# A two-layer graph kernel: the similarity phase turned so that a batch has its own 64 rows, and its small products on 64x64 tiles

## Chip, cores and metric

One NeuronCore of a Trainium2 chip runs the whole kernel. The metric is the device time of one launch in microseconds (us), the median of three runs for the kernel before.

## What is computed

`x` holds 128 batches of 64 nodes with 512 features each, and `adj` is a 64x64 matrix of zeros and ones with a full diagonal. Layer 0 mixes the nodes of a batch and normalises the rows. Layer 1 projects each row with two weight matrices, makes two 64x64 similarity matrices per batch (cosine and distance), masks them with `adj`, makes their rows sum to one, blends them, and applies the blend to the values:

```python
x = layernorm(x + einsum('bnf,nm->bmf', x, adj * adj) + bias)
h = x
z_l, z_g, v = h @ W_lang.T, h @ W_grav.T, h @ W_V.T
zn  = z_l / norm(z_l)
A_l = relu(zn @ zn^T) * not_eye
d2  = max(sq_i + sq_j - 2 z_g @ z_g^T, 0)
A_g = exp(-d2 / (2 sigma^2)) * not_eye
K   = w_l * rowsum1(A_l * adj) + (1 - w_l) * rowsum1(A_g * adj)
out = layernorm(h + (K @ v) @ W_O.T)
```

## The kernel before, in words

The program is written engine by engine, each with its own list of steps and hand-written semaphore waits, so the order on an engine is the order of the code. The work is cut into 16 groups of 8 batches (`GB`), 512 rows (`ROWS`) each, four tiles ("pairs" `p`) of 128 rows. `iteration(g)` on each engine is one turn of a software pipeline; turns 1 to 12 are a loop, the first and the last three are written out. One turn works on three groups at once: the next group's layer 0 (`mix`, then `y`, `h`), this group's projections and similarity matrices, and the previous group's last product (`attend`) and output normalisation. Products take float16 operands in high and low parts, three products for one.

TensorE's order in a turn before the change, with the lines of the profile:

- `mix(nxt, 0)` (L462), 64x64 tiles; `project` 0 to 2 (L503), 128x128; `diagonal_blocks(g, 0)` (L515), 64x64; `mix(nxt, 1)`; `project` 4 to 6. Before `project(g, 0)` TensorE waits for `ht_hi` and `ht_lo`, the transposed `h` of this group, which SyncE's queue brings by eight transposing DMAs (L363) in the turn before. Before the last product of `project(g, 2)` it waits for `ht_turn` (L382, L383), and for `relu_ready`, since `project` overwrites the bank `ps_t`.
- `kernel_t(before)` (L619): sixteen 64-column products turn the previous group's kernel matrix, held as `ks_hi` and `ks_lo`.
- `diagonal_blocks(g, 1)` (L515), then `attend_gate` (L631), a one-column product that carries the waits of `attend` (L650, 64x64 tiles).
- `values(g, 0)` (L545), 128x64 tiles in pairs: two products with outputs on partitions 0 to 63 and 64 to 127 run side by side.
- `gram(g)` (L559): for each batch the stationary operand is its 128 projected rows `p_hi`/`p_lo` (both sides, "lang" on partitions 0 to 63 of the output and "grav" on 64 to 127), and 64 columns of `ht` are moved past it, twelve products a batch, 96 in all, into `ps_t`.
- `values(g, 1..3)`, `third_norm` (L468, one column), `spread` (L589: a 128x128 float32 product of 512 columns that puts the inverse norms on every row), `symmetrise` (L598 and L600: sixteen float32 products of 64 columns, 128x64 tiles, that add the transposed square), then the next turn's `mix`.

Beside it run, for the similarity phase: ScalarE's `t_copy` (L818), `rectify` (L822, 64 partitions x 512), `exponent` (L828, 64 x 512), `ks_high` (L832), `kt_high` (L836); VectorE's `diagonals`, `squared_norms`, `shifted` (L1079), `diagonal_matrices` (L1084), `similarities` (L1091), `gravities` (L1096), row sums, `scale_rows` (L1125), `rows_low` (L1129), `kt_low` (L1060); and GpSimd's `t_diagonal` (L1496) and `inverse_norm` (L1502). VectorE's `residual` (L1135) waits for `attend`; `norm_rows` (L1045) makes the next group's `h` behind it, ScalarE's `h_high` (L801) its float16 part, and SyncE's transposes start from that. ScalarE's `x_squares` (L786) needs an `x_in` load that SyncE issues behind the store of the previous output, which waits for ScalarE's `normalise` (L853).

```python
            def turn(g):
                if g is not groups[0]:
                    sp.wait_ge(proj_done, g.prev().count(12, 8))
...
                    sp.dma_start(ht_turn[GR, part, :, :], part_t[g.parity][L, 1:4, :]).then_inc(ht_turned, 16)
```

Of the kernel before, what the change touches and what calls it, by code (L numbers as in the profile page):

```python
# [29 lines left out]
P = 128  # L30
# [28 lines left out]
def resnorm_graph_kernel(nc, x, adj, bias, w_lang, w_grav, w_v, w_o, gate, log_sigma, out):  # L59
# [20 lines left out]
    with ctx:  # L80
# [77 lines left out]
        w_spread = sb("w_spread", [P, P])  # L158
        eye2 = sb("eye2", [P, N])
        eye_g = sb("eye_g", [P, N])  # L160
        eye_l = sb("eye_l", [P, N])
# [24 lines left out]
        wside = sb("wside", [P, 1])  # L186
# [10 lines left out]
        kt_scale = sb("kt_scale", [P, 1])  # L197
# [91 lines left out]
        spread_done = sem("spread_done")  # L289
        sim_ready = sem("sim_ready")  # L290
        relu_ready = sem("relu_ready")
        exp_ready = sem("exp_ready")
        grav_ready = sem("grav_ready")
        deg_ready = sem("deg_ready")
        ks_ready = sem("ks_ready")
        kshi_ready = sem("kshi_ready")
        kslo_ready = sem("kslo_ready")
# [16 lines left out]
        o_moved = sem("o_moved")  # L314

        def by_batch(tile, lo=0, hi=P):
            return tile[lo:hi, :].rearrange("p (b n) -> p b n", b=GB)

        def over_columns(small, lo=0, hi=P):

            return small[lo:hi, :].unsqueeze(2).to_broadcast([hi - lo, GB, N])

        def over_batches(square_, lo=0, hi=P):

            return square_[lo:hi, :].unsqueeze(1).to_broadcast([hi - lo, GB, N])
# [113 lines left out]
        def _(pe):  # L439
# [30 lines left out]
            def project(g, j, first, mixed=None):  # L470
# [18 lines left out]
                for n, (k, a, b) in enumerate(passes):  # L489
                    if n == len(passes) - 1 and j == 2:  # L490
                        pe.wait_ge(ht_turned, g.count(64, 64))
                        if first:
                            pe.wait_ge(l_turned[0], 160)
                            pe.wait_ge(m_copied, DC)
                        else:
                            pe.wait_ge(relu_ready, g.prev().count(1, 1))
                        if mixed:
                            mix_waits(mixed, 1)
                    if n == len(passes) - 1 and j == 6:
                        pe.wait_ge(plo_ready, g.count(8, 3))  # L500
                        if first:
                            pe.wait_ge(l_turned[1], 160)
                    pe.matmul(unit_bank[j][:, :], a[s][:, blk(k, c), :], b[g.parity][:, k, :],  # L503
                              start=(n == 0), stop=False, skip_group_check=True)

            def diagonal_blocks(g, side):
# [21 lines left out]
                for n, (w, x) in enumerate(products):  # L528
# [1058 lines left out]
```

## Time and profile before

| what | value |
|---|---|
| runs of the kernel before | 563.0, 563.18, 567.66 us; median 563.18 us |
| the profiled execution's own time | 562.77 us |
| span of its profile | 561.0 us |
| granted TensorE clock, mean | 0.996 of full speed |
| TensorE busy | 542.1 us, 97% |
| VectorE busy | 459.0 us, 82% |
| ScalarE busy | 391.6 us, 70% |
| GpSimd busy | 210.0 us, 37% |

The span is the time from the first to the last profiled instruction; 1.8 us of the execution's own time lie around it. "PEld" is the engine's weight load, which runs beside its matmuls. Matmuls overlap, so a row's duration is how long one product is in the array, and what it costs is the distance from its start to the next start.

### The profile page before, as it was taken

What the parts mean: (1) busy time and instruction counts of PE and PEld (TensorE: products, weight loads), DVE (VectorE), ACT (ScalarE), POOL (GpSimd) and SP (SyncE); (2) the same over time, 40 slices, a digit from 0 to 9 for tenths busy, and PEclk for the clock granted to TensorE, in tenths of its full rate; (3) what the DMA queues carried; (4) which work ended last, traced back from release to release, by engine and by line L of the source; (5) the groups of instructions that cost most, each with busy time, mean ns of one, the idle gap of its engine ahead of it and who ended that gap; (6) DMA issues with size and microseconds to landing.
All of it is one profiled execution on the core that took longest, in us unless ns stands there. A gap on an engine that the chain in (4) does not pass through costs nothing.

```text
span 561.0 us, 16752 instructions
## 1 busy us (share of the span) xinstructions
PE 542.1 (97%) x6545; PEld 287.6 (51%) x6545; DVE 459.0 (82%) x1014; ACT 391.6 (70%) x794; POOL 210.0 (37%) x230
## 2 busy tenths in 40 slices
PE   9989979999999999999999999999999999998994
PEld 7534535546454545546464545445454545454452
DVE  1677778788897979798998979797988979897674
ACT  1577837777778788787878687777787784746453
POOL 1123542634343353635243442636352533404021
PEclk9999999999999999999999999999999999999998
DMA  8854461473725445554726354455637252515203
GB/s 246 234 136 86 90 139 39 84 193 67 192 60 158 92 118 130 120 150 83 188 58 180 71 146 106 104 150 111 160 75 192 54 147 25 137 50 95 96 2 150
DMA packets 98430, 66.07 MB, mean 118 GB/s; under 512 B 73696, under 2 KB 77792, under 8 KB 98400
## 3 DMA queue, kind: packets, MB, share of 16 engines
q1 hardware_dynamic: 98400, 65.66, 48.3%
q8 instruction: 20, 0.33, 0.3%
q14 instruction: 10, 0.08, 0.1%
HBM read 21.27 MB, written 16.78 MB: 68 GB/s over the span
## 4 chain that ended last, share of the span: by engine, by line
PE 83%; SPq 6%; DVE 4%; DMA 2%; issue 2%; ACT 1%; POOL 0%; POOLq 0%; DVEq 0%; ACTq 0%
PE proj L545 20%; PE proj L503 16%; PE ps_k L545 7%; PE ps_t L559 7%; PE proj L515 6%; PE ps_k L503 5%; PE ps_k L515 4%; PE front L462 4%; SPq L363 3%; PE ps_v L589 2%; PE ps_t L598 2%; PE ps_t L650 2%; PE ps_t L515 2%; PE front L650 2%; SPq L374 1%
## 5 line engine op out<-in xcount | busy, mean ns | idle before, releaser
L1466 POOL TENSOR_TENSOR x_lo<-x_in,x_hi 128x512 f16<-128x512 f32 x60 | 70.7, 1181 | 142.9 <-ACT x_hi L797 142.9
L545 PE MATMUL proj<-m_hi,ht_hi 128*64 128x512 f16 x384 | 73.8, 381 | 0.0
L545 PE MATMUL proj<-m_lo,ht_hi 128*64 128x512 f16 x384 | 73.5, 379 | 0.0
L545 PE MATMUL proj<-m_hi,ht_lo 128*64 128x512 f16 x384 | 73.4, 379 | 0.0
L515 PE MATMUL proj<-ht_turn,l_turn 64*64 64x512 f16 x432 | 68.1, 379 | 0.0
L807 ACT ACTIVATE p_hi<-proj 128x512 f16<-128x512 f32 x96 | 51.4, 593 | 20.2 <-PE proj L515 20.2
L1065 DVE TENSOR_TENSOR p_lo<-proj,p_hi 128x512 f16<-128x512 f32 x96 | 60.4, 682 | 6.0 <-ACT p_hi L807 6.0
L801 ACT ACTIVATE h_hi<-h 128x512 f16<-128x512 f32 x64 | 39.9, 629 | 35.2 <-DVE h L1045 34.7
L1496 POOL TENSOR_TENSOR t_diag<-t_sb,eye 128x512 f32<-128x512 f32 x15 | 24.0, 1602 | 92.5 <-ACT t_sb L818 92.5
L1045 DVE TENSOR_SCALAR h<-y,mv,rstd 128x512 f32<-128x512 f32 x64 | 48.5, 764 | 2.8 <-POOL rstd L1454 1.4
L853 ACT ACTIVATE o<-o,nmr,rstd 128x512 f32<-128x512 f32 x60 | 45.5, 803 | 0.5
L559 PEld LDWEIGHTS ps_t<-ht_hi,p_hi 128*128 128x128 f16 x480 | 42.0, 98 | 6.2 <-issue 6.2
L1014 DVE SCALAR_TENSOR_TENSOR y<-front,xinv,bias_b 128x512 f32<-128x512 f32 x60 | 44.4, 742 | 0.6 <-PE front L462 0.2
L791 ACT ACTIVATE x_in<-x_in,xscale 128x512 f32<-128x512 f32 x60 | 42.8, 717 | 2.4 <-POOL xscale L1458 2.3
L559 PE MATMUL ps_t<-ht_hi,p_hi 128*128 128x64 f16 x480 | 43.7, 193 | 0.0
L1033 DVE BATCH_NORM_STATS2 stats<-y 128x6 f32<-128x512 f32 x64 | 43.6, 686 | 0.1
L559 PE MATMUL ps_t<-ht_hi,p_lo 128*128 128x64 f16 x480 | 43.6, 193 | 0.0
L559 PE MATMUL ps_t<-ht_lo,p_hi 128*128 128x64 f16 x480 | 43.6, 193 | 0.0
L848 ACT ACTIVATE o_square<-o,omean 128x512 bf16<-128x512 f32 x60 | 42.4, 715 | 0.7 <-DVE omean L1143 0.7
L559 PEld LDWEIGHTS ps_t<-ht_lo,p_hi 128*128 128x128 f16 x480 | 42.2, 98 | 0.0
L559 PEld LDWEIGHTS ps_t<-ht_hi,p_lo 128*128 128x128 f16 x480 | 42.2, 98 | 0.0
L503 PE MATMUL proj<-ht_hi,l_lang_hi 128*128 128x512 f16 x96 | 36.5, 381 | 5.2 <-DMA ht_lo<-h_lo 3.7
(293 smaller groups left out, 1673.1 us busy)
## 6 DMA issues: line engine op xcount, KB each, us to landing
x_in<-in_x SPq DMA_DIRECT2D x32, 512.0 KB, 7.1
out<-o SPq DMA_DIRECT2D x15, 1024.0 KB, 5.3
ht_turn<-ht_hi SPq DMA_DIRECT2D x16, 192.0 KB, 2.8
ht_turn<-ht_lo SPq DMA_DIRECT2D x16, 192.0 KB, 2.8
ht_turn<-ht_hi SPq DMA_DIRECT2D x16, 128.0 KB, 2.4
ht_turn<-ht_lo SPq DMA_DIRECT2D x16, 128.0 KB, 2.6
w_raw_lang<-in_L_gnn_W_lang SPq DMA_DIRECT2D x4, 256.0 KB, 3.2
o<-in_L_gnn_W_O SPq DMA_DIRECT2D x1, 1024.0 KB, 10.0
```

The source lines that it names most:

```text
L503: pe.matmul(unit_bank[j][:, :], a[s][:, blk(k, c), :], b[g.parity][:, k, :], start=(n == 0), stop=False, skip_group_check=True)
L515: return pe.matmul(unit_bank[4 * side + c][cols, :], w, x, start=start, stop=True, skip_group_check=True)
L545: mm = pe.matmul(value_bank[p][q * N:(q + 1) * N, :], a[g.parity][:, k, rows:rows + N], b[:, k, :], start=(n == 0), stop=(n == len(passes) ...
L559: mm = pe.matmul(ps_t[:, b * N:(b + 1) * N], a[:, c, b, :, :].rearrange("p s n -> p (s n)"), t[g.parity][:, c, b * N:(b + 1) * N], start=( ...
L791: act.activation(x_in[g.parity][:, p, :], x_in[g.parity][:, p, :], ACT.Copy, scale=xscale[g.parity][:, 0:1]).then_inc(xscaled_ready, 1)
L807: act.activation(p_hi[:, j % 4, :, j // 4, :], by_batch(unit_bank[j]), ACT.Copy).then_inc(phi_ready, 1)
L853: act.activation(o[:, p, :], o[:, p, :], ACT.Identity, scale=rstd2[:, p:p + 1], bias=nmr2[:, p:p + 1]).then_inc(out_ready, 1)
L1014: dve.scalar_tensor_tensor(out=y[:, MIXED[p], :], in0=front[p % 2][:, :], scalar=xinv[g.parity][:, 0:1], in1=bias_b[:, :], op0=ALU.mult, o ...
L1033: dve.bn_stats(stats1[:, MIXED[p], :], y[:, MIXED[p], :]).then_inc(stats1_ready, 1)
L1045: dve.tensor_scalar(h[g.parity][:, p, :], y[:, p, :], mv1[:, p, 0:1], rstd1[:, p:p + 1], ALU.subtract, ALU.mult).then_inc(h_ready, 1)
L1065: dve.tensor_tensor(p_lo[:, j % 4, :, j // 4, :], by_batch(unit_bank[j]), p_hi[:, j % 4, :, j // 4, :], ALU.subtract).then_inc(plo_ready, 1)
L1466: pool.tensor_tensor(x_lo[:, p, :], x_in[g.parity][:, p, :], x_hi[:, p, :], ALU.subtract).then_inc(xlo_ready, 1)
```

## The change

The output of `gram` is turned: the stationary operand is now `ht` of one batch (64 columns), the moving operand its 128 projected rows. Two batches sit side by side on 128x64 tiles, batch q on partitions 64q to 64q+63, with "lang" and "grav" as neighbouring blocks of 64 columns. Everything behind it follows this layout: elementwise steps take 128 partitions x 256 columns instead of 64 x 512; `symmetrise` comes ahead of `spread`, and both use 64x64 tiles, as does `kernel_t`; the two sides are scaled and added (`scale_rows`, the new `sum_sides`) before the turn, so `kernel_t` takes float32 `ks_sb` with 64 columns for both sides and `ks_high`, `rows_low` go. The exponential takes the diagonal as a bias and is cut into four instructions. `attend_gate` goes; its waits stand inside `diagonal_blocks`, and `sem_inc` instructions carry the last wait at three places. `third_norm` stands ahead of `values(g, 3)` on 128x64 tiles. GpSimd gets two small steps.

```diff
-            def diagonal_blocks(g, side):
+            def diagonal_blocks(g, side, attended=None, nxt=None):
...
                 for n, (w, x) in enumerate(products):
+                    if attended and n == len(products) - 1:
+                        attend_waits(g, attended, nxt)
                     quarter(3, L, L, w, x, start=(n == 0))
                     quarter(3, GR, GR, w, x, turned=2)
...
             def gram(g, first):
...
-                for b in range(GB):
-                    for n, (c, a, t) in enumerate(passes):
-                        mm = pe.matmul(ps_t[:, b * N:(b + 1) * N],
-                                       a[:, c, b, :, :].rearrange("p s n -> p (s n)"),
-                                       t[g.parity][:, c, b * N:(b + 1) * N],
...
+                for p in range(PAIRS):
+                    for n, (c, t, a) in enumerate(passes):
+                        mm = gram_pair(g, p, c, t, a, p == 0 and n == 0, n == len(passes) - 1)
...
+            def gram_pair(g, p, c, t, a, start, stop):
+
+                for q in range(2):
+                    b = batch_of(p, q)
+                    mm = pe.matmul(ps_t[q * N:(q + 1) * N, p * P:(p + 1) * P],
+                                   t[g.parity][:, c, b * N:(b + 1) * N],
+                                   a[:, c, b, :, :].rearrange("p s n -> p (s n)"),
+                                   start=start, stop=stop, skip_group_check=True)
+                return mm
...
-                pe.matmul(ps_v[:, :], w_spread[:, :], r_sb[:, :],
-                          start=True, stop=True, skip_group_check=True).then_inc(spread_done, 1)
...
+            def symmetrise(g, first):
+
+                for side in range(2):
+                    for p in range(PAIRS):
+                        if side == 1 and p == PAIRS - 1:
+                            pe.wait_ge(r_ready, g.count(1, 1))
...
+                            pe.sem_inc(spread_clear, 1)
+                        for q in range(2):
+                            half, at = slice(q * N, (q + 1) * N), p * P + side * N
+                            mm = pe.matmul(ps_t[half, at:at + N], t_sb[half, at:at + N], eye2[half, :],
+                                           start=False, stop=True, skip_group_check=True)
+                mm.then_inc(sym_done, 1)
+
+            def spread(g, mixed=None, third=None):
+
+                for q in range(2):
+                    if q and mixed:
                         mix_waits(mixed, 0, third)
...
+                        pe.sem_inc(mix_clear, 1)
+                    half = slice(q * N, (q + 1) * N)
+                    mm = pe.matmul(ps_v[half, 0:PAIRS * N], w_spread[half, :], r_sb[half, :], start=True, stop=True,
+                                   skip_group_check=True)
+                mm.then_inc(spread_done, 1)
...
+            def kernel_t(g):
+
+                for p in range(PAIRS):
+                    for q in range(2):
+                        half = slice(q * N, (q + 1) * N)
+                        mm = pe.matmul(ps_v[half, p * N:(p + 1) * N], ks_sb[half, p * N:(p + 1) * N], eye2[half, :],
+                                       start=True, stop=True, skip_group_check=True)
                 mm.then_inc(kt_done, 1)
...
-                pe.matmul(ps_v[:, 0:1], ones16[:, :], ones16[:, 0:1], start=True, stop=True, skip_group_check=True)
+                pe.wait_ge(ktlo_ready, before.count(1, 1))
+                pe.sem_inc(attend_clear, 1)
...
-                act.activation(e_sb[L, :], ps_t[L, :], ACT.Relu).then_inc(relu_ready, 1)
-
...
+                act.activation(of_side(e_sb, 0), of_side(ps_t, 0), ACT.Relu).then_inc(relu_ready, 1)
...
+                for p in range(PAIRS):
+                    at = slice(p * P + N, p * P + P)
+                    exp = act.activation(e_sb[:, at], ps_t[:, at], ACT.Exp, scale=cexp[:, 0:1], bias=exp_bias[:, p:p + 1])
+                exp.then_inc(exp_ready, 1)
...
-                if has_prev:
-                    ks_high(before)
...
-            def rows_low(g):
-                dve.wait_ge(kshi_ready, g.count(1, 1))
-                dve.tensor_tensor(ks_lo[:, :], ks_sb[:, :], ks_hi[:, :], ALU.subtract).then_inc(kslo_ready, 1)
+            def sum_sides(g):
+                dve.wait_ge(scaled_ready, g.count(1, 1))
+                dve.tensor_tensor(by_slot(ks_sb), of_side(c_sb, 0), of_side(c_sb, 1), ALU.add).then_inc(ks_ready, 1)
```

TensorE, the end of a loop turn of the kernel before: the last products of `values(g, 3)`, then `third_norm`, `spread`, `symmetrise`, and the next turn's `mix`.

```order
L545 MATMUL proj<-m_hi,ht_lo 64x512 x2
L468 MATMUL front<-xsum,ones 128x1 [waits sum_ready,xsum_ready]
...
L589 MATMUL ps_v<-r_sb,w_spread 128x512 [waits sum_ready,r_ready,shifted_ready]
L598 MATMUL ps_t<-eye_l,t_sb 64x64 [waits t_ready]
L600 MATMUL ps_v<-eye_g,r_sb 64x64
...
L598 MATMUL ps_t<-eye_l,t_sb 64x64 [waits xbase_ready,h_ready,xlo_ready]
L600 MATMUL ps_v<-eye_g,r_sb 64x64
L462 MATMUL front<-x_hi,wmix_hi 64x512 x4
```

The same place of the changed kernel (its own line numbers: L577 is `values`, L633 `symmetrise`, L644 `spread`, L481 `mix`):

```order
L577 MATMUL proj<-m_hi,ht_lo 64x512 [waits shifted_ready,t_ready]
L577 MATMUL proj<-m_hi,ht_lo 64x512
L633 MATMUL ps_t<-eye,t_sb 64x64 x14
L633 MATMUL ps_t<-eye,t_sb 64x64 [waits r_ready,sum_ready]
L633 MATMUL ps_t<-eye,t_sb 64x64
L644 MATMUL ps_v<-r_sb,w_spread 64x256
L644 MATMUL ps_v<-r_sb,w_spread 64x256 [waits xbase_ready,xlo_ready,h_ready]
L481 MATMUL front<-x_hi,wmix_hi 64x512 x4
```

The order names a float32 product once, though the profile shows two passes of each. `symmetrise` has moved ahead of `spread`, its waits stand ahead of the last pair of `values`, the one-column product is gone from here, and no row between `symmetrise` and `mix` has 128 rows of weights any more.

TensorE between the last projection and `attend`, before:

```order
L619 MATMUL ps_v<-eye_16,ks_hi 64x64 [waits kslo_ready]
L619 MATMUL ps_v<-eye_16,ks_hi 64x64 x7
L619 MATMUL ps_v<-eye_16,ks_lo 64x64 x8
...
L631 MATMUL ps_v<-ones 128x1 [waits y_ready]
```

and in the changed kernel (L531 is `project`, L653 `kernel_t`, L543 `diagonal_blocks`, L683 `attend`):

```order
L531 MATMUL proj<-ht_hi,l_grav_lo 128x512 [waits ks_ready,plo_ready]
L653 MATMUL ps_v<-eye,ks_sb 64x64 x8
...
L543 MATMUL proj<-ht_lo,l_grav_hi 64x512 [waits y_ready,ktlo_ready]
L543 MATMUL proj<-ht_turn,l_turn 64x512 x2
L543 MATMUL proj<-ht_lo,l_grav_hi 64x512
L683 MATMUL ps_t<-uv,kt_hi 64x512 x2
```

Sixteen float16 products have become eight of float32, and the waits of `attend` stand ahead of the last four quarters of `diagonal_blocks`.

## Rows read from the trace of the kernel before

**Rows 1.** The page: busy time of TensorE, and the chain that ended last.

```profile
PE 542.1 (97%) x6545; PEld 287.6 (51%) x6545; DVE 459.0 (82%) x1014; ACT 391.6 (70%) x794; POOL 210.0 (37%) x230
...
PE 83%; SPq 6%; DVE 4%; DMA 2%; issue 2%; ACT 1%; POOL 0%; POOLq 0%; DVEq 0%; ACTq 0%
```

**Rows 2.** Windows: one turn; length, busy us (instructions) by engine, clock, DMA.

```profile
297.58:328.69 31.11, 31.11 (x406) 16.39 (x402) 27.37 (x59) 24.14 (x49) 13.31 (x15) 1.00 0.51 123
```

**Rows 3.** Timeline of TensorE in that turn: start, duration, instruction, count.

```profile
309.05 0.32 PE L619 MATMUL ps_v<-eye,ks_hi 128*64 128x64 f16 x8
309.20 0.29 PE L619 MATMUL ps_v<-eye,ks_lo 128*64 128x64 f16 x8
309.42 0.40 PE L515 MATMUL ps_k<-ht_hi,l_grav_hi 64*64 64x512 f16 x1
...
311.60 0.40 PE L650 MATMUL ps_t<-uv,kt_hi 64*64 64x512 f16 x2
...
315.73 0.20 PE L559 MATMUL ps_t<-ht_hi,p_hi 128*128 128x64 f16 x1
...
318.51 0.19 PE L559 MATMUL ps_t<-ht_hi,p_lo 128*128 128x64 f16 x1
318.64 0.41 PE L545 MATMUL proj<-m_hi,ht_hi 128*64 128x512 f16 x2
...
326.21 0.38 PE L545 MATMUL proj<-m_hi,ht_lo 128*64 128x512 f16 x2
326.57 1.10 PE L589 MATMUL ps_v<-r_sb,w_spread 128*128 128x512 f32 x2
327.60 0.27 PE L598 MATMUL ps_t<-eye_l,t_sb 128*64 128x64 f32 x1
...
328.69 0.41 PE L462 MATMUL front<-x_hi,wmix_hi 64*64 64x512 f16 x4
328.93 0.39 PE L462 MATMUL front<-x_hi,wmix_lo 64*64 64x512 f16 x4
...
329.46 0.39 PE L503 MATMUL proj<-ht_hi,l_lang_hi 128*128 128x512 f16 x1
```

**Rows 4.** The same timeline: two row halves at work in one bank, `ps_t`.

```profile
303.67 0.38 PE L515 MATMUL ps_t<-ht_hi,l_lang_hi 64*64 64x512 f16 x1
303.67 0.38 PE L515 MATMUL ps_t<-ht_turn,l_turn 64*64 64x512 f16 x1
```

**Rows 5.** Timeline of TensorE in the last group: float32 `kernel_t`, then `values(g, 3)`.

```profile
547.27 0.63 PE L609 MATMUL ps_v<-eye,ks_sb 128*64 128x64 f32 x16
547.73 0.39 PE L545 MATMUL proj<-m_hi,ht_hi 128*64 128x512 f16 x2
```

**Rows 6.** Timelines of SyncE's queue, VectorE and ScalarE, on the way to `ht`.

```profile
139.53 1.26 SPq L363 DMA_TRANSPOSE ht_lo<-h_lo  x1
...
325.46 1.26 SPq L363 DMA_TRANSPOSE ht_lo<-h_lo  x1
...
312.59 0.75 DVE L1135 SCALAR_TENSOR_TENSOR o<-ps_t,ku_scale,h 128x512 f32<-128x512 f32 x1 [0.31 <-PE front L650]
...
311.77 0.63 ACT L786 ACTIVATE x_square<-x_in 128x512 bf16<-128x512 f32 x1 [0.21 <-DMA x_in<-in_x]
```

**Rows 7.** Timeline of TensorE: the first product on group 3's `ht`.

```profile
142.84 0.39 PE L503 MATMUL proj<-ht_hi,l_lang_hi 128*128 128x512 f16 x1
```

**Rows 8.** The chain in order of time, where TensorE waited for `ht`.

```profile
108.99 2.52 DMA ht_lo<-h_lo
111.74 4.06 PE proj L503 x18
...
515.90 1.55 issue
```

**Rows 9.** Groups of instructions by line: ScalarE's steps of the similarity phase.

```profile
L828 ACT ACTIVATE e_sb<-ps_v,cexp 64x512 f32<-64x512 f32 x16 | 10.9, 682 | 0.4
L836 ACT ACTIVATE kt_hi<-ps_v 128x256 f16<-128x256 f32 x16 | 6.1, 383 | 22.7 <-PE ps_v L619 22.7
```

More of the change, by code:

```diff
@@ L468, in x_norm, with x_norm_halves, project @@
                 pe.matmul(at, ones16[:, :], xsum[:, :], start=True, stop=True).then_inc(xnorm_done, 1)
-            def project(g, j, first, mixed=None):
+            def x_norm_halves(g, at):
+                for q in range(2):
+                    mm = pe.matmul(at[q * N:(q + 1) * N, :], ones16[:, 0:N], xsum[:, :], start=True, stop=True)
+                mm.then_inc(xnorm_done, 1)
+            def project(g, j, first, mixed=None, before=None):
                 c, s = j % 4, ("lang", "grav")[j // 4]
@@ L542, in values @@
                         pe.wait_ge(wt_lo, 2 + k + 1)
+                    if summed and n == len(passes) - 1:
+                        symmetrise_waits(g)
                     for q in range(2):
@@ L592, in symmetrise @@
-            def symmetrise(g, mixed=None, third=None):
-                pe.wait_ge(t_ready, g.count(1, 1))
-                for b in range(GB):
-                    if mixed and b == GB - 1:
-                        mix_waits(mixed, 0, third)
-                    pe.matmul(ps_t[L, b * N:(b + 1) * N], t_sb[:, b * N:(b + 1) * N],
-                              eye_l[:, :], start=False, stop=True, skip_group_check=True)
-                    mm = pe.matmul(ps_v[GR, b * N:(b + 1) * N], r_sb[:, b * N:(b + 1) * N],
-                                   eye_g[:, :], start=False, stop=True, skip_group_check=True)
-                mm.then_inc(sym_done, 1)
@@ L701, in iteration @@
                 project(g, 5, first)
-                project(g, 6, first)
+                project(g, 6, first, before=before)
                 if has_prev:
                     kernel_t(before)
-                diagonal_blocks(g, 1)
+                diagonal_blocks(g, 1, before, nxt)
                 if has_prev:
-                    attend_gate(g, before, nxt)
                     attend(before, 0, ku_bank)
@@ L714, in iteration @@
                     values(g, 2)
-                    values(g, 3)
                     if has_square:
                         third_norm(g, third, first)
-                    spread(g, first)
-                    symmetrise(g, split, third)
+                    values(g, 3, summed=True)
+                    symmetrise(g, first)
+                    spread(g, split, third)
                 else:
@@ L724, in iteration @@
                     last_residual(g, 1)
-                    spread(g, first)
-                    symmetrise(g)
+                    symmetrise_waits(g)
+                    symmetrise(g, first)
+                    spread(g)
                     values(g, 1)
@@ L744, in _ @@
             gram_of("lang")
-            pe.wait_ge(dve_const, 7)
-            pe.matmul(ps_v[L, 0:N], mask[:, :], eye_l[:, :], start=True, stop=True).then_inc(mask_turned, 1)
+            pe.wait_ge(dve_const, 5)
+            for half in (L, GR):
+                mm = pe.matmul(ps_v[half, 0:N], mask[half, :], eye2[half, :], start=True, stop=True)
+            mm.then_inc(mask_turned, 1)
             pe.wait_ge(x_loaded[0], 32)
```

189 lines of the change are left out of this document (95 added, 94 removed).

## The prediction

> **What bounds the kernel now.** I read the page first [rows 1]: TensorE is busy 97% of the span and holds 83% of the chain that ended last, no other engine over 6%. The windows view of one turn [rows 2] shows the same where it matters: 31.11 us long, TensorE busy for all of it at the full clock (1.00, the 2.4 GHz level), VectorE for 27.4, ScalarE for 24.1. Then the timeline of TensorE in that turn [rows 3]: the reader is to see that starts follow each other with no pause but a short one wherever the tile shape changes. In steady turns the kernel is TensorE's instruction list added up. So the change is priced as the distance between starts, not by durations. Last I asked what stands just behind TensorE [rows 6, 8], since a saving ends where the next chain begins.
>
> **Prices from the rows.** A pair of 512-column products costs 0.216 us (36 of them from 318.64, the last starting at 326.21) [rows 3]. A 64-column product on the full array costs 29 ns: 96 starts from 315.73 to 318.51. A change of tile shape costs 0.10 us (318.51 to 318.64, less 0.03) and makes the first slot behind it 0.02 longer (328.69 to 328.93 is 0.24, not 0.22). Where the shape stays there is no such gap even if the type changes: float32 `kernel_t` of the last group hands over to float16 `values` at 547.73, 0.46 after its start, eight pair slots of 58 ns [rows 5]. A float32 product is two passes, 0.43 each at 512 columns (1.03 from 326.57 to 327.60 holds two, a gap and a longer first slot).
>
> **TensorE, part by part, 309.05 to 329.46 of the turn [rows 3].**
> - `kernel_t`, 309.05 to 309.42, 0.37: the new one is four pairs in float32, two passes each, eight slots of 58 ns plus 0.05 for the first: 0.51. **+0.14.**
> - `diagonal_blocks` and the gate, 309.42 to 311.60, 2.18: nine slots of four quarters, now in the same shape as what stands on either side, 9 x 0.216 = 1.94. **-0.24.**
> - `attend` and `values(g, 0)`, 311.60 to 315.73, 4.13: no change of shape ahead of `attend` or behind `values`. **-0.12.**
> - `gram`, 315.73 to 318.64, 2.91: 48 pairs of 128 columns. A column costs (0.216 - 0.029)/448 us, so a slot is 56 ns, together 2.69, and the shape does not change. **-0.22.** The columns moved are the same; nearly all of this is the shape change and the small fixed part of fewer slots.
> - `values(g, 1..3)` with the one-column product, 318.64 to 326.57, 7.93: the norm keeps its 0.04 (326.21 to 326.57 less a slot and a gap), one shape change remains. **-0.03.**
> - `spread`, 326.57 to 327.60, 1.03: two tiles side by side, 256 columns, two passes of 0.217. **-0.60.**
> - `symmetrise`, 327.60 to 328.69, 1.09: again 16 pair slots and the longer first one, 0.98, but `mix` follows in the same shape. **-0.11**, and **-0.02** in `mix`.
>
> Sum: **-1.20 us a turn**, of 31.11. Thirteen shape changes a turn become six.
>
> Two assumptions carry it. The first is that two 64-column weight loads hide under a 56 ns slot. In the old `kernel_t`, which is 128x64 tiles too, four pairs start in 0.15 us (309.05 to 309.20), so a pair of such loads takes no more than 37 ns. Bounds: slots of 56 ns, or, if loads were fully exposed, of about 0.1 us (a shape change, which exposes one load, costs that). I take the former, being the nearest form. The Trainium skill speaks against this change here: "TensorEngine Tiling (Array Packing)", Restrictions, says that column tiling turns the fast weight load off, and "TensorE: Matmul & The Clock Gate", LDWEIGHTS, gives columns divided by 1.2 in ns, 53 for 64 columns. As an estimate from that page, two such loads in series would make a slot 107 ns and `gram` 5.1 us. The row of 37 ns for a pair says otherwise.
>
> The second is that two row halves work in one bank at once. In `diagonal_blocks` they already do: both products into `ps_t` that start at 303.67 [rows 4] use different row halves and different output halves, at the same instant.
>
> **The other engines.** ScalarE: `rectify` takes the 128x256 form, 383 ns, `ks_high` goes; the exponential was one of 682 ns with 512 columns and becomes four of 64. From 682 and 383 a column costs up to 1.2 ns, so 64 columns cost from 0.16 (383 less 192 columns) to 0.38 (nothing but the fixed part); with scale and bias I take 0.3, 1.2 in all [rows 9]. Bounds 0.6 and 4 x 0.68 = 2.7. Net before the stores: +0.3, against `sym_done` coming 0.35 earlier relative to `mix`, since `spread` now stands behind it. VectorE loses about 1 us a turn; both have slack, so I price them at nothing, unless they lengthen the chain below.
>
> **What is late next.** The next `project` needs `ht`. Its last transpose is issued at 325.46 and lands about 2.52 later [rows 6, 8], 327.98; where TensorE really waited it started 0.23 after the landing (108.99 + 2.52, then 111.74). So `ht` allows a start at 328.21, and the start is 329.46 [rows 3]: **slack 1.25 us, and 1.20 is cut.** The chain is tied to TensorE: `residual` starts when `attend` ends, after 0.31 of idle on VectorE [rows 6], and `attend` comes 0.10 to 0.12 earlier; ScalarE's branch waited 0.21 for `x_in` in `x_squares`. So I move the chain 0.1 earlier and leave TensorE the bound in most turns, by 0.1 to 0.2. Each 0.1 us that this chain grows beyond that costs 0.1 a turn.
>
> **The sum over the kernel.** Ten turns, `project` of group 3 (142.84 [rows 7]) to that of group 13, are steady: 10 x 1.20, less 0.1 for two with a later landing, 11.9. The turn before them has `ht` at 139.53 + 2.52 + 0.23 = 142.28 against 142.84: 0.6. Turns 0 and 1 and the two last hand-overs end in waits for `ht` (such as 111.74, and 1.55 at 515.90 [rows 8]) and keep their length. In the tail, behind the last such wait, the same blocks give -0.12, -0.34, -0.73, and `kernel_t` between two `values` costs two shape changes, +0.3: -0.9. Together -13.4. For jitter against so thin a margin I give back 0.7: -12.7. The profiled execution, 562.77, becomes 550.1; it lies 0.4 below the median, so **550.5 us**.
>
> **Rivals.**
> - *The `ht` chain takes over.* If the four exponentials cost the upper bound, the store and the `x_in` load behind them slip, and `h_high` with them. Margin 0.1 to 0.2, excess 0.5 to 1 us: half of the gain goes, 556. For it: slack and cut are nearly equal. Against it: VectorE and ScalarE get less work. Chance 0.20.
> - *The three `sem_inc` carriers make TensorE drain.* As much as a shape change each, 0.1 to 0.12: +0.33 a turn, 554. No row shows one; waits inside `symmetrise` left its 58 ns rhythm alone. 0.08.
> - *Slower: row halves take turns in a bank.* It decides in `kernel_t`, `symmetrise` and `spread`, where both halves write one bank: +0.46, +0.93, +0.43 = +1.82 a turn against -1.20, so +0.6 over ten turns and about 2 in the tail and the start: 571. [Rows 4] is against it. The Trainium skill states it as a rule: "TensorEngine Tiling (Array Packing)", Gotcha 1: PSUM Pressure, says that different row tiles cannot use one PSUM bank at a time. By that rule 571. 0.04.
> - *Slower: weight loads exposed in `gram`.* 48 slots of 0.1 or more, +2.2 to +2.6 a turn, 575 to 580. 0.03.
> - *It does not pay at all:* the turn stays at 31.1 because another chain, unseen, is as long: 562. 0.05.
>
> **Chances and range.** The forecast has 0.60, its own range 548 to 554. A measurement of this kernel can tell about 1% from no change. Faster by over 1% (below 557.5): the forecast, the carriers and most of the first rival, 0.87. Within 1%: 0.06. Slower: 0.07. The range reaches from every steady turn at its full cut and more than that at the ends, 546.5, to the first rival, 557.
>
> **What would show it.** Right: turns of 29.9 us; 48 gram pairs 56 ns apart; no gap at `values` to `gram`, `kernel_t` to `diagonal_blocks` to `attend`, or `symmetrise` to `spread` to `mix`; about 0.25 us between landing and `project`. Wrong: single starts in `symmetrise` (the bank), gram slots of 0.1 us (the loads), TensorE idle ahead of L531 with a DMA as releaser (the chain), or a gap at a `sem_inc`.

## The result, and the profile after

| | before | after |
|---|---|---|
| median, us | 563.78 (562.16 to 567.66, 20 runs) | 559.95 (557.82 to 565.79, 20 runs) |
| ratio, 95% interval | 1 | 0.993 (0.991 to 0.995) |
| profiled span, us; mean clock | 561.0; 0.996 | 559.0; 0.985 |

The prediction was 550.5 us with a range of 546.5 to 557: the kernel gained 0.7%, and not 2.3%. Here and below, a ratio leaves out runs more than 1.5% above the fastest of the same kernel, while medians and ranges hold every run. The page of the changed kernel, busy time and the chain that ended last:

```profile
PE 530.4 (95%) x6577; PEld 302.0 (54%) x6577; DVE 450.5 (81%) x1012; ACT 385.5 (69%) x827; POOL 207.9 (37%) x261
...
PE 45%; DVE 18%; DMA 11%; SPq 10%; issue 7%; ACT 4%; POOL 3%; DVEq 0%; POOLq 0%; ACTq 0%
```

TensorE has 11.7 us less to do [rows 1], but the span fell by 2.0 only, and TensorE's share of the last chain fell from 83% to 45%. VectorE, the DMAs and SyncE's queue took over. The waits view names the place:

```profile
PE proj L531 <- DMA ht_lo<-h_lo: 13.1, 12, 4.1
```

The numbers are 13.1 us in total, 12 times, 4.1 us the longest: TensorE waited for the transposed `h` ahead of `project`. Two more such waits, of 2.13 and 0.43 us, stand under other names. The timeline of TensorE in the turn that starts at 300.40 shows that the work itself came out as planned:

```profile
311.10 0.56 PE L653 MATMUL ps_v<-eye,ks_sb 64*64 64x64 f32 x12
...
313.42 0.51 PE L683 MATMUL ps_t<-uv,kt_hi 64*64 64x512 f16 x2
...
317.56 0.22 PE L598 MATMUL ps_t<-p_hi,ht_hi 128*64 128x128 f16 x2
317.61 0.22 PE L598 MATMUL ps_t<-p_hi,ht_lo 128*64 128x128 f16 x2
...
320.24 0.38 PE L577 MATMUL proj<-m_hi,ht_hi 128*64 128x512 f16 x2
...
328.14 1.15 PE L633 MATMUL ps_t<-eye,t_sb 64*64 64x64 f32 x32
329.12 0.39 PE L644 MATMUL ps_v<-r_sb,w_spread 64*64 64x256 f32 x2
...
330.93 0.39 PE L531 MATMUL proj<-ht_hi,l_lang_hi 128*128 128x512 f16 x1 [0.56 <-DMA ht_lo<-h_lo]
```

The reader is to see three things: `kernel_t` to `attend` takes 2.32 us (2.55 before [rows 3]); `gram` takes 2.68, 48 slots of 56 ns, with nothing between it and its neighbours; and at the end of the turn there are 0.56 us in which TensorE waits for the last transpose. So a turn is not 31.10 or 29.90 us but 30.56, the mean of ten (300.40 to 330.93 is 30.53). Where the transposes lose their time stands in three timelines of the same turn, of VectorE, GpSimd and SyncE's queue:

```profile
320.71 0.54 DVE L1077 TENSOR_SCALAR h<-y,mv,rstd 128x512 f32<-128x512 f32 x1
321.18 1.77 DVE L1082 TENSOR_TENSOR h_lo<-h,h_hi 128x512 f16<-128x512 f32 x1
322.87 1.38 DVE L1077 TENSOR_SCALAR h<-y,mv,rstd 128x512 f32<-128x512 f32 x1
```

```profile
321.12 1.28 POOL L1529 TENSOR_TENSOR t_diag<-t_sb,eye 128x512 f32<-128x512 f32 x1 [5.91 <-ACT t_sb L854]
```

```profile
320.95 1.26 SPq L382 DMA_TRANSPOSE ht_hi<-h_hi  x1
322.97 1.19 SPq L382 DMA_TRANSPOSE ht_lo<-h_lo  x1
```

And the same three in the kernel before (VectorE, GpSimd, SyncE's queue):

```profile
319.24 0.68 DVE L1050 TENSOR_TENSOR h_lo<-h,h_hi 128x512 f16<-128x512 f32 x1
```

```profile
319.42 1.64 POOL L1496 TENSOR_TENSOR t_diag<-t_sb,eye 128x512 f32<-128x512 f32 x1 [6.49 <-ACT t_sb L818]
```

```profile
318.91 1.26 SPq L363 DMA_TRANSPOSE ht_hi<-h_hi  x1
320.22 1.27 SPq L363 DMA_TRANSPOSE ht_lo<-h_lo  x1
```

Before, GpSimd's `t_diag` starts 0.17 us behind VectorE's second `h_lo`, and the `h_lo` takes 0.68. After, it starts 0.05 ahead of it, and the same VectorE instruction takes 1.77. That `h_lo` now ends at 322.94, and the fourth transpose, issued 1.31 behind the third before, is issued 2.02 behind it. The last one lands 30.30 us after the turn's first product and not 29.65. `t_diag` waits for ScalarE's copy of `gram`'s output, and `gram` ends 0.44 us earlier in the turn (19.84 after its start, 20.28 before); so `t_diag` came forward by 0.34, and VectorE's `h_lo` by only 0.12.

The kernel before has the same reversal once, in its turn 14 (VectorE, then GpSimd), and pays the same price for it:

```profile
506.13 1.76 DVE L1050 TENSOR_TENSOR h_lo<-h,h_hi 128x512 f16<-128x512 f32 x1
```

```profile
506.01 1.33 POOL L1496 TENSOR_TENSOR t_diag<-t_sb,eye 128x512 f32<-128x512 f32 x1 [6.60 <-ACT t_sb L818]
```

A second loss stands in the windows view, TensorE's granted clock in the idle time ahead of three `project`s and behind it; first the changed kernel, then the one before:

```profile
79.20:84.20 5.00, 4.96 (x12) 1.75 (x13) 1.54 (x5) 0.00 (x0) 0.00 (x0) 0.50 0.98 241
112.20:115.10 2.90, 0.00 (x0) 0.00 (x0) 2.40 (x6) 2.90 (x8) 1.49 (x3) 1.00 0.31 54
115.10:118.80 3.70, 3.68 (x10) 1.36 (x11) 3.61 (x8) 2.40 (x4) 1.15 (x1) 0.54 0.93 242
512.70:514.80 2.10, 0.04 (x2) 0.00 (x0) 1.62 (x4) 1.74 (x5) 0.68 (x1) 1.00 0.60 63
514.80:518.20 3.40, 3.33 (x8) 1.20 (x9) 2.29 (x7) 2.91 (x6) 0.00 (x0) 0.50 0.68 168
```

```profile
76.80:79.30 2.50, 0.00 (x0) 0.01 (x1) 2.47 (x4) 1.90 (x3) 0.47 (x1) 1.00 0.43 88
79.30:83.00 3.70, 3.70 (x17) 1.58 (x17) 3.56 (x10) 0.00 (x0) 1.05 (x1) 1.00 0.92 247
111.70:115.40 3.70, 3.66 (x17) 1.61 (x18) 3.60 (x9) 3.62 (x6) 0.00 (x0) 1.00 0.80 209
517.40:521.10 3.70, 3.65 (x17) 1.69 (x18) 3.28 (x8) 2.77 (x4) 0.00 (x0) 1.00 0.58 129
```

TensorE is done sooner, but the transposes are not: it stands idle 4.1 us ahead of turn 1 (2.5 before), 2.9 ahead of turn 2 (1.2) and 2.1 ahead of turn 15 (1.5). Behind each of them the clock is at 0.50, the 1.2 GHz level, for the whole stretch or most of it. In 5.00 us from 79.20 it gets through 12 products where the kernel before had 17 in 3.70.

The starts of `project` show where the forecast 13.4 us went. From group 0 to group 3: 98.1 us before, 102.8 after, so 4.7 longer where 0.6 less was forecast. Group 3 to 13: 311.0 and 305.6, so 5.4 shorter of 11.9 forecast. Group 13 to the end: 107.1 and 105.8, 1.3 shorter where 0.9 was forecast.

### The profile page after: what moved, and what is told of

It is laid out like the page before. It is cut to its first block, busy times and chain, and to the rows that moved or that the text cites. A ratio compares the mean times of both kernels' runs of the same rounds, so it can differ in the third digit from the quotient of the medians.

```text
span 559.0 us, 16966 instructions
## 1 busy us (share of the span) xinstructions
PE 530.4 (95%) x6577; PEld 302.0 (54%) x6577; DVE 450.5 (81%) x1012; ACT 385.5 (69%) x827; POOL 207.9 (37%) x261
## 4 chain that ended last, share of the span: by engine, by line
PE 45%; DVE 18%; DMA 11%; SPq 10%; issue 7%; ACT 4%; POOL 3%; DVEq 0%; POOLq 0%; ACTq 0%
PE proj L531 17%; SPq L382 8%; PE proj L543 7%; DMA ht_lo<-h_lo 6%; PE ps_k L531 5%; DVE h_lo L1082 5%; DVE h L1077 5%; DVE o L1168 4%; PE proj L577 3%; POOL h_lo L1504 3%; PE ps_k L543 2%; DVE p_lo L1097 2%; DMA x_in<-in_x 2%; PE front L481 2%; DMA o<-in_L_gnn_W_O 2%
## 5 line engine op out<-in xcount | busy, mean ns | idle before, releaser
L577 PE MATMUL proj<-m_hi,ht_hi 128*64 128x512 f16 x384 | 73.6, 379 | 0.0
L577 PE MATMUL proj<-m_lo,ht_hi 128*64 128x512 f16 x384 | 73.5, 379 | 0.0
L577 PE MATMUL proj<-m_hi,ht_lo 128*64 128x512 f16 x384 | 73.5, 379 | 0.0
L543 PE MATMUL proj<-ht_turn,l_turn 64*64 64x512 f16 x432 | 70.2, 379 | 0.0
L531 PE MATMUL proj<-ht_hi,l_lang_hi 128*128 128x512 f16 x96 | 39.0, 406 | 15.7 <-DMA ht_lo<-h_lo 13.1
L1529 POOL TENSOR_TENSOR t_diag<-t_sb,eye 128x512 f32<-128x512 f32 x15 | 20.8, 1386 | 84.6 <-ACT t_sb L854 84.6
L1087 DVE TENSOR_TENSOR uv<-proj,uv 128x512 f16<-128x512 f32 x48 | 33.0, 687 | 23.0 <-ACT uv L848 22.5
L1077 DVE TENSOR_SCALAR h<-y,mv,rstd 128x512 f32<-128x512 f32 x64 | 47.1, 741 | 2.8 <-POOL rstd L1487 1.4
L1504 POOL TENSOR_TENSOR h_lo<-h,h_hi 128x512 f16<-128x512 f32 x30 | 40.9, 1365 | 13.3 <-ACT h_hi L837 13.3
L598 PE MATMUL ps_t<-p_hi,ht_hi 128*64 128x128 f16 x512 | 43.8, 219 | 0.3 <-DVE o L1168 0.2
L598 PE MATMUL ps_t<-p_hi,ht_lo 128*64 128x128 f16 x512 | 43.8, 219 | 0.0
L598 PE MATMUL ps_t<-p_lo,ht_hi 128*64 128x128 f16 x512 | 43.8, 219 | 0.0
L1082 DVE TENSOR_TENSOR h_lo<-h,h_hi 128x512 f16<-128x512 f32 x34 | 37.1, 1098 | 4.0 <-ACT h_hi L837 4.0
```

The source lines that it names most:

```text
L543: return pe.matmul(unit_bank[4 * side + c][cols, :], w, x, start=start, stop=True, skip_group_check=True)
L577: mm = pe.matmul(value_bank[p][q * N:(q + 1) * N, :], a[g.parity][:, k, rows:rows + N], b[:, k, :], start=(n == 0), stop=(n == len(passes) ...
L598: mm = pe.matmul(ps_t[q * N:(q + 1) * N, p * P:(p + 1) * P], t[g.parity][:, c, b * N:(b + 1) * N], a[:, c, b, :, :].rearrange("p s n -> p ...
L1077: dve.tensor_scalar(h[g.parity][:, p, :], y[:, p, :], mv1[:, p, 0:1], rstd1[:, p:p + 1], ALU.subtract, ALU.mult).then_inc(h_ready, 1)
L1082: dve.tensor_tensor(h_lo[:, p, :], h[g.parity][:, p, :], h_hi[:, p, :], ALU.subtract).then_inc(hlo_ready, 1)
L1504: pool.tensor_tensor(h_lo[:, p, :], h[g.parity][:, p, :], h_hi[:, p, :], ALU.subtract).then_inc(hlo_ready_pool, 1)
```

## The experiments

Theory A: VectorE's second `h_lo` and GpSimd's `t_diag` hold each other up, the first to start wins, and that one reversal costs 0.55 to 0.65 us a turn. Theory B: the long idle times bring the clock down, and that costs some 4 to 6 us.

**e1_order.** One wait on GpSimd, so that `t_diag` starts behind the `h_lo` as it did before:

```diff
             def t_diagonal(g):
                 pool.wait_ge(t_ready, g.count(1, 1))
+                pool.wait_ge(h_ready, g.next().count(4, 3))
```

> The changed kernel with one wait more: GpSimd's t_diag (line 1529) waits also for VectorE's third h of the next group (h_ready at 3), so that it starts just behind VectorE's second h_lo (line 1082) and not just ahead of it. Theory A (the two instructions exclude each other, the first to start holds the other up, and the late second h_lo lengthens the chain of transposes): the second h_lo takes 0.68 us and not 1.77, the fourth transpose is issued some 0.7 us earlier, the last transpose lands 0.6 to 0.65 us earlier after the start of the turn's first product, TensorE's wait of 0.53 to 0.58 us ahead of each project goes, a steady turn falls from 30.55 to 29.9 or 30.0 us, and the kernel by 11 x 0.55 = 6 us or so, to 553 to 554 us (ratio to the kernel before 0.982 to 0.984). Rival A' (the chain of transposes is late because TensorE's cut did not move its start, whatever h_lo takes): h_lo is short and turns stay at 30.55 us, 560 us.

Measured: 553.77 us (548.99 to 556.10, 6 runs), ratio 0.984 (0.980 to 0.987). Its timelines of VectorE and GpSimd, and the window of one turn:

```profile
313.86 0.68 DVE L1082 TENSOR_TENSOR h_lo<-h,h_hi 128x512 f16<-128x512 f32 x1
```

```profile
314.08 1.58 POOL L1530 TENSOR_TENSOR t_diag<-t_sb,eye 128x512 f32<-128x512 f32 x1 [6.18 <-DVE h L1077]
```

```profile
293.09:322.99 29.90, 29.90 (x405) 17.34 (x403) 26.73 (x60) 23.79 (x52) 13.26 (x17) 1.00 0.54 128
```

Theory A holds, and A' falls. The turn is 29.90 us with TensorE busy for all of it: to 0.01 us what the prediction had added up. From group 3 to 13 the profile has 299.3 us and not 305.6: one wait, added to an engine off the path, is worth 6.3 us there, at the full clock. By the medians the kernel gained 6.2; by the ratios, 0.993 and 0.984, it gained 5.2, since the kernel before measured 562.82 beside this run and 563.78 beside the changed one. The profiled execution took 548.99 us, the fastest of the six. It also gained 4.5 us in the start, where the clock was at the lower level for less of the 5 us behind the idle time ahead of turn 1, a mean of 0.71 and not 0.50:

```profile
79.30:84.30 5.00, 5.00 (x17) 2.01 (x18) 1.72 (x5) 0.00 (x0) 0.00 (x0) 0.71 0.93 232
```

**e4_shift_before and e8_shift2_before.** The other way round: the order of starting is changed in the kernel before, by a copy that nobody reads ahead of the second `h_lo` (256 columns, then 512).

```diff
                     norm_rows(nxt, 2, before)
+                    dve.tensor_scalar(pad[:, :], bias_b[:, 0:256], 1.0, None, ALU.mult)
                     h_low(nxt, 1)
```

> The kernel before with one VectorE instruction more (256 columns copied into a tile that nobody reads, some 0.3 us) ahead of the second h_lo, so that it starts behind GpSimd's t_diag and not 0.17 us ahead of it. Theory A: the second h_lo takes 1.6 to 1.8 us and not 0.68, so 0.3 us of work costs 1.3 us of the chain; t_diag takes 1.3 and not 1.64; the slack between the last transpose and project falls from 1.25 to 1.48 us to 0 to 0.4, and the kernel stays within 1 us of 563. Rival (no order of starting, h_lo is lengthened by whatever runs beside it): h_lo stays near 0.7 to 1.0 us and the slack falls by 0.3 to 0.6.

> The kernel before with 512 columns copied ahead of the second h_lo, some 0.55 us, where the 256 columns of e4_shift_before (0.3 us) left it starting within 0.03 us of GpSimd's t_diag and still running in 0.68 us. Theory A: t_diag now starts 0.2 us or more ahead, the second h_lo takes 1.6 to 1.8 us, the last transpose lands 1.2 to 1.5 us later than before, the slack ahead of project falls from 1.3 to 1.5 us to about 0 to 0.2 (some turns 0.1 us longer), time within 1 us of 563. Rival (h_lo is lengthened by something of the changed kernel alone): h_lo stays at 0.68 and the slack at 1.3.

Measured: e4_shift_before 562.44 us (560.62 to 564.30, 10 runs), ratio 0.998 (0.996 to 1.001); e8_shift2_before 570.35 (568.53 to 571.55, 4 runs), ratio 1.013 (1.010 to 1.016). Timelines of VectorE and GpSimd, e4_shift_before first:

```profile
318.38 0.68 DVE L1051 TENSOR_TENSOR h_lo<-h,h_hi 128x512 f16<-128x512 f32 x1
```

```profile
318.36 1.84 POOL L1498 TENSOR_TENSOR t_diag<-t_sb,eye 128x512 f32<-128x512 f32 x1 [6.48 <-ACT t_sb L819]
```

and e8_shift2_before, with TensorE's row ahead of `spread`:

```profile
323.60 1.77 DVE L1051 TENSOR_TENSOR h_lo<-h,h_hi 128x512 f16<-128x512 f32 x1
```

```profile
323.44 1.38 POOL L1498 TENSOR_TENSOR t_diag<-t_sb,eye 128x512 f32<-128x512 f32 x1 [6.49 <-ACT t_sb L819]
```

```profile
331.20 1.10 PE L590 MATMUL ps_v<-r_sb,w_spread 128*128 128x512 f32 x2 [0.47 <-issue]
```

In e4_shift_before the two start 0.02 us apart by the profile and the `h_lo` keeps its 0.68, so in these turns the expectation was not put to the test: the copy was too short. Only in turn 0 did it reverse the order; there `t_diag` starts 0.22 us ahead and `h_lo` takes 1.76. In e8_shift2_before it is 0.16 behind and takes 1.77, in the old kernel: the cause is the order and nothing of the change. Its expected time was wrong. The transposes had room (the last one landed 1.0 us ahead of `project`), but VectorE's list behind the `h_lo` had none: the copy and the longer `h_lo` make `r_sb`, the operand of `spread`, late, TensorE idles 0.47 ahead of `spread`, and a turn is 31.7. VectorE's row for it ends at 331.09, 0.11 us ahead of that product:

```profile
330.41 0.68 DVE L1085 TENSOR_TENSOR r_sb<-eye,rr 64x512 f32<-64x512 f32 x1 [0.36 <-POOL rr L1504]
```

**e3_gate and e7_order_gate.** The one-column product between `diagonal_blocks` and `attend` put back, on the changed kernel and on e1_order:

```diff
-                pe.sem_inc(attend_clear, 1)
+                pe.matmul(ps_v[:, 0:1], ones16[:, :], ones16[:, 0:1], start=True, stop=True, skip_group_check=True)
...
-                diagonal_blocks(g, 1, before, nxt)
+                diagonal_blocks(g, 1)
                 if has_prev:
+                    attend_waits(g, before, nxt)
```

> The changed kernel with the one-column 128x128 product ahead of attend put back in place of the semaphore increment, its waits behind diagonal_blocks as before: two shape changes and a drain more on TensorE, priced at 0.24 us a turn in the prediction. Theory A (TensorE has 0.53 to 0.58 us to spare in each steady turn of the changed kernel, since the transposes end last): TensorE's idle ahead of project falls by about 0.24 us to 0.3, turns stay at 30.55 and the kernel within 0.5 us of 560, unless the later attend moves the residuals and with them h. If TensorE itself bounds the turn: 0.24 x 13 = 3 us slower, 563 us.

> The wait of e1_order, with the one-column product ahead of attend put back as in e3_gate. In e3_gate a steady turn grew by 0.22 us although TensorE stood idle 0.55 us in it: attend came 0.24 us later, VectorE's residuals with it, and behind them the second h_lo and the transposes. Theory: with the order mended the product costs the same 0.22 to 0.24 us a turn, a steady turn is 30.12 us, the kernel 3 us slower than e1_order, 557 us. If the product costs only where the chain of transposes ends last, less than 0.1 us a turn.

Measured: e3_gate 561.73 us (559.73 to 565.42, 10 runs), ratio 0.999 (0.996 to 1.002); e7_order_gate 556.29 (552.15 to 558.45, 6 runs), ratio 0.987 (0.984 to 0.991). TensorE in e3_gate, and below it VectorE's first `residual` there and in the changed kernel:

```profile
311.18 0.18 PE L664 MATMUL ps_v<-ones 128*128 128x1 bf16 x1
311.28 0.40 PE L683 MATMUL ps_t<-uv,kt_hi 64*64 64x512 f16 x2
...
328.67 0.39 PE L531 MATMUL proj<-ht_hi,l_lang_hi 128*128 128x512 f16 x1 [0.54 <-DMA ht_lo<-h_lo]
```

```profile
312.27 0.75 DVE L1169 SCALAR_TENSOR_TENSOR o<-ps_t,ku_scale,h 128x512 f32<-128x512 f32 x1 [0.30 <-PE front L683]
```

```profile
314.52 0.75 DVE L1168 SCALAR_TENSOR_TENSOR o<-ps_t,ku_scale,h 128x512 f32<-128x512 f32 x1
```

The first expectation, turns that stay at 30.55, was wrong; what it named as the exception, a later `attend` that moves the residuals, is what happened, and that is the lesson of the run. TensorE idles just as long with the product as without (0.54 and 0.56), yet the mean turn grew from 30.56 to 30.80 us: the idle time was not slack. `residual` starts 14.34 us after the turn's first product and not 14.12, and behind it stand in VectorE's list the `h`s, the second `h_lo` and so the fourth transpose. TensorE's work ahead of `attend` is on the same ring of waits as the transposes. That its work behind `attend` had room follows from the idle time, but no run lengthened it. In e7_order_gate TensorE bounds the turn, 30.13 us, 0.23 more than 29.90.

**e2_fill and e11_fill32.** The clock. The idle time ahead of turns 1 and 15 is filled with products that nobody reads: 15 and 7 in float16, or 4 and 2 in float32.

```diff
+            def hold_clock(g, products):
+                pe.wait_ge(ulo_ready, g.count(4, 2))
+                for _ in range(products):
+                    pe.matmul(ps_k[:, :], ones[:, :], m_f32[:, 0, :], start=True, stop=True)
...
                     spread(g, split, third)
+                    if first:
+                        hold_clock(g, 4)
+                    if not has_split:
+                        hold_clock(g, 2)
```

> The changed kernel with products that nobody reads (128x512, into the free bank ps_k) in the idle time of TensorE ahead of turn 1 (15 products, 3.2 us, ahead of the mix) and ahead of turn 15 (7 products, 1.5 us). Theory B (the granted clock fell to the 1.2 GHz level because TensorE stood idle 4.1 and 2.1 us there): granted clock 1.00 behind them, the 18 products of project in turn 1 take 3.7 us and not 6.4, those of turn 15 about 1.6 us less for the stretch, and the kernel is some 4 us shorter, 556 us; at the least 3. Rival B' (the idle time and not the clock sets those stretches, what follows waits for the transposes anyway): clock 1.00 but the start of turn 2's project and the end of the kernel stay within 0.5 us, 560 us.

> The changed kernel as it is, with float32 products ahead of turn 1 (4) and turn 15 (2), to price the clock alone without the stops of e2_fill. Theory B: clock 1.00 behind both, turn 1's project 3.7 to 4.1 us (6.4 before), turn 2 starts some 3 us earlier than 115.1, steady turns stay at 30.55; 555 to 557 us, ratio to the kernel before 0.985 to 0.989. If the fall of the clock cost nothing in the end: 559 to 560.

Measured: e2_fill 559.21 us (554.25 to 566.00, 4 runs), ratio 0.987 (0.982 to 0.991); e11_fill32 556.21 (554.87 to 557.86, 6 runs), ratio 0.988 (0.985 to 0.990). Windows of e11_fill32 behind the filled idle times, and a steady turn:

```profile
78.85:83.85 5.00, 4.86 (x34) 2.08 (x38) 4.62 (x12) 0.15 (x1) 1.31 (x1) 1.00 0.96 242
511.10:515.50 4.40, 3.85 (x18) 1.61 (x18) 2.93 (x8) 2.95 (x6) 0.00 (x0) 1.00 0.69 189
294.43:324.93 30.50, 29.96 (x402) 17.32 (x403) 27.24 (x60) 23.63 (x52) 13.25 (x17) 1.00 0.52 125
```

The clock is 1.00 behind both, 34 products in 5.00 us where there were 12. From group 1's `project` to group 3's it is 62.8 us and not 68.4; steady turns are still 30.5. Theory B holds. The clock alone is worth 3.7 us of the kernel by the medians, 3.0 by the ratios (0.993 and 0.988). In the profiles the start gains 5.6 and turn 15 gains 1.0 (43.2 us and not 44.2), but turns 13 and 14 are 2.4 us longer than in the changed kernel; why is open. Turn 2 was not filled and kept its clock here: its idle time is 1.6 us now and not 2.9, since turn 1 is no longer slow.

**e5_order_fill2, e6_order_fill3, e10_order_length, e9_order_fill32.** Both cures together, 14 float16 products ahead of turn 1 and 6 ahead of turn 15; the same with the loop's first two turns written out and 5 more ahead of turn 2; the same 20 products with one column each; and 4 and 1 in float32.

```diff
             iteration(Group(0, 0), has_prev=False, has_next=True, has_split=True, has_square=True)
-            with engine.Fori(0, G // 2 - 2) as i:
+            iteration(Group(0, 1), has_prev=True, has_next=True, has_split=True, has_square=True)
+            iteration(Group(1, 0), has_prev=True, has_next=True, has_split=True, has_square=True)
+            with engine.Fori(1, G // 2 - 2) as i:
```

> The wait of run e1_order and the products of run e2_fill together (14 products ahead of turn 1, 6 ahead of turn 15). Theories A and B both, with separate places: steady turns 29.90 us as in e1_order, granted clock 1.00 in turns 1 and 15, the 18 products of turn 1 take 3.7 to 3.9 us where e1_order took 5.08. Profiled span some 1.5 to 3 us below e1_order's 547.2, median 549 to 551 us, since e1_order's other runs showed lower mean clocks (0.984 to 0.991) than its profiled one (0.993). If the fall of the clock is not what the idle time brings, no gain over 553.8.

> As e5_order_fill2, and the loop's first pair of turns written out, with 5 products more ahead of turn 2, where TensorE stood idle 1.9 us in e1_order. In e1_order's profile the clock held in turn 2, so theory B gives here the same span as e5_order_fill2 within 0.7 us, and a median lower by up to 1 us if turn 2 loses its clock in some runs; written-out turns that cost code loading of their own would show as turns 1 to 3 longer by some 0.5 us or more.

> As e5_order_fill2, with one column in each of the 20 products and not 512: the same number of instructions in the same places, next to no work (some 1 us in the idle time). If the stops at the loop's jumps in e5_order_fill2 come from the length of TensorE's code: 38 or so transfers of instructions again, stops of 3 to 5 us ahead of some odd turns, 560 us or more. If they came from what the products did: 20 transfers, no stops, 553 to 554 us as e1_order.

> The wait of e1_order, and the idle time ahead of turns 1 and 15 filled by five float32 products of 128x512 (4 and 1, an estimated 0.85 us each from the 0.213 us of a 128x128 float32 product at the kernel's start), where e5_order_fill2 took 20 float16 ones and its TensorE then stood still 4 us at two jumps of the loop, with 38 transfers of instructions in its profile against 20 in e1_order. Theory: five products leave the loop's code where it was as good as: 20 or 21 transfers, no stop at the loop's jumps, clock 1.00 in turn 1, its 18 products 3.7 to 4.1 us; the profiled span 1 to 2 us below e1_order's 547.2 and the median 549 to 552 us. If any lengthening of TensorE's code brings the stops, they are there again and the kernel is above 555.

| run | median, us | ratio (95%) | transfers of instructions |
|---|---|---|---|
| e5_order_fill2 | 566.55 (549.10 to 572.29, 12 runs) | not given | 38 |
| e6_order_fill3 | 593.88 (587.81 to 594.98, 7 runs) | 1.055 (1.052 to 1.058) | 63 |
| e10_order_length | 568.33 (561.72 to 576.42, 4 runs) | not given | 29 |
| e9_order_fill32 | 550.84 (548.45 to 551.66, 5 runs) | 0.978 (0.976 to 0.981) | 20 |

The transfers are those of DMA queue 8 in the profile; the kernel before, the changed one, e1_order and e11_fill32 have 20, e2_fill has 29. The expectations of the first three missed: e5_order_fill2 was to take 549 to 551 us, and one of its twelve runs did (549.10), which leaves no room for the stops described below, so they do not come in every execution; e6_order_fill3 was to be within 1 us of it and is the slowest kernel of all; e10_order_length was to show 38 transfers if the length of the code did it, or 20 if not, and showed 29 and a stop. Here are the rows of e5_order_fill2 (TensorE's timeline, then its DMA view) and the same two views of e10_order_length:

```profile
206.60 0.64 PE L486 MATMUL front<-x_hi,wmix_hi 64*64 64x512 f16 x4 [4.19 <-issue]
```

```profile
q8 instruction: 38, 0.62, 0.5%
```

```profile
209.56 0.41 PE L486 MATMUL front<-x_hi,wmix_hi 64*64 64x512 f16 x4 [4.10 <-issue]
```

```profile
q8 instruction: 29, 0.48, 0.4%
```

TensorE stands still for 4 us at a jump of the loop, between `spread` and the next `mix`, waiting for nothing that the profile shows: twice in e5_order_fill2, once in e10_order_length. With two of the loop's turns written out, in e6_order_fill3, it stops at four of the loop's jumps, for 5 to 6 us in two pieces each. The run e2_fill, with 22 products, has one such stop in its profiled execution, one of its slower ones (561.78 us):

```profile
205.59 0.41 PE L486 MATMUL front<-x_hi,wmix_hi 64*64 64x512 f16 x4 [4.67 <-issue]
```

Twenty products of one column do it too, so it goes with how many instructions there are and not with the work in them. Why 20 products tip it and 5 do not was not tried. Five float32 products give the clock without the stops; the filling and the window behind it in e9_order_fill32:

```profile
74.68 3.17 PE L467 MATMUL ps_k<-m_f,ones 128*128 128x512 f32 x7
```

```profile
78.70:83.70 5.00, 4.88 (x34) 2.10 (x38) 4.86 (x12) 0.63 (x1) 1.31 (x1) 1.00 0.96 238
```

e9_order_fill32 beats both kernels: 2.2% below the one before (1.9 to 2.5). Order and clock add up: by the medians 6.2 and 3.7 us alone, 9.1 together; by the ratios 5.2 and 3.0, together 8.4.

## Why the prediction missed

- **TensorE's list: right.** -1.20 us a turn was forecast, 31.10 to 29.90; e1_order, where nothing else bounds, has 29.90. `gram` takes 2.68 us (2.69 forecast), `kernel_t` to `attend` 2.32 (2.45 forecast), `attend` to `gram` 4.14 (4.01 forecast). The last two are off by 0.13 in opposite directions and right together, so a gain was booked one block too late.
- **"So I move the chain 0.1 earlier": wrong, and the main miss.** The slack of 1.25 us was read correctly. But the chain grew by 0.65 us after the turn's first product (29.65 to 30.30) and did not shrink by 0.1. With 1.20 cut from 1.25, that makes 0.6 us of waiting a turn, some 6.5 us over ten. With the order mended (e1_order) the last transpose lands 0.06 us earlier than before, averaged over ten turns, so only the reversal was missing from this step. The prediction followed the chain's links and their releasers, not what runs beside each of them: the 0.17 us between the starts of `h_lo` and `t_diag` was in the trace, so was the price of a reversal (1.76 in turn 14), and the earlier end of `gram` was one of its own terms.
- **The rival that named this outcome had another mechanism.** "The `ht` chain takes over" gave 556, by four exponentials at their upper price. The chain did take over, by 0.6 us and inside that rival's 0.5 to 1; the exponentials had no part in it, since e1_order keeps them and has turns of 29.90.
- **"Turns 0 and 1 and the two last hand-overs keep their length": wrong at both ends.** A turn that waits for `ht` keeps its length only at the same clock. A faster TensorE ahead of a fixed landing is a TensorE idle for longer, and behind 4.1, 2.9 and 2.1 us of idle it ran at half speed. The start (group 0 to 3) became 4.7 us longer where 0.6 less was forecast; filling the idle time, in e11_fill32, takes 5.6 us of the start away. The tail was forecast 0.9 shorter, and is 1.3, but by luck: turns 13 and 14, which were to keep their length, are 2.0 shorter, and turn 15 to the end, which was to be 0.9 shorter, is 0.7 longer, its first products at half speed. The prediction took turn 13 for one that ends in a wait; in the kernel before, TensorE does not idle there.
- **The account.** Between the profiled executions (562.77 and 560.85) the miss is 10.7 us against the 550.1 of the prediction: 6.5 in the ten turns and 5.3 in the start, less 0.4 in the tail and the 0.7 given back for jitter.
- **"Row halves take turns in a bank": did not happen.** `symmetrise` does eight pairs of two-pass products, 16 slots, into one bank in 0.98 us (328.14 to 329.12), as priced for pairs side by side. The Trainium skill, "TensorEngine Tiling (Array Packing)", Gotcha 1: PSUM Pressure, has different row tiles not share a bank at a time; the rows here show two row halves, with outputs on different partitions, at work in one bank, and the measurement decides against the rule for this form.
- **"Weight loads exposed in `gram`" and "the `sem_inc` carriers": did not happen.** Slots are 56 ns, and there is no pause at any of the three.

With both losses taken back, e9_order_fill32 stands at 550.84 us, 0.3 from the forecast. In its profile the ten turns are 11.8 us shorter than before (11.9 forecast), the start 0.8 (0.6) and the tail 1.4 (0.9); this profiled execution is 2.4 us below the run's median. TensorE's price list was good; what was missing were the two ways in which the rest of the chip answers to a faster TensorE.

## What to carry to other kernels

When an edit moves the start of one engine's instruction by a few tenths of a microsecond, look at every pair of VectorE and GpSimd instructions that start close together on the way to the next bound, and fix their order with a wait where it matters. When the engine that gets faster waits anywhere for something that stays where it is, add to that wait and ask what its clock does. And idle time ahead of a product is not slack for all the work in front of it: it is none if that work feeds the ring that ends the wait.

## What the runs showed of the hardware

- Two instructions, each with two inputs in SBUF, one on VectorE (`h_lo`, 0.68 us alone) and one on GpSimd (`t_diag`, 1.28): with `t_diag` 0.05 or 0.16 us ahead, `h_lo` takes 1.77; with `h_lo` 0.17 or 0.22 ahead, `t_diag` takes 1.58 to 1.64; with the profile's starts 0.02 apart, `h_lo` keeps its 0.68 and `t_diag` takes 1.84. The Trainium skill, "SBUF — State Buffer", Who interferes with whom, has it as a rule: such a VectorE instruction contends with a GpSimd one that reads SBUF, and "Issue order, not op shape, decides who blocks." The trace agrees in both directions.
- The granted clock was at 0.50 to 0.54 behind idle times of 4.1, 2.9 and 2.1 us in the changed kernel, and at 1.00 behind 2.5, 1.2 and 1.5 us in the one before and 1.9 us in e1_order. So the length of the idle time alone does not decide: 2.5 kept the clock where 2.1 lost it, and 4.2 in e3_gate left 0.72 over 5.00 us where 4.1 in the changed kernel left 0.50.
- Twenty instruction pairs more on TensorE ahead of and behind the loop took the transfers of instructions from 20 to 29 or 38, and stopped TensorE for about 4 us at some of the loop's jumps in the profiled executions; one of e5_order_fill2's twelve was fast enough to have had none.
